# Blocks of zeros multiplied by TensorE ahead of three early steps of a fused attention and FFN kernel

**Trace summary.** One profiled execution on the slowest core, in us unless ns is written; L12 is line 12 of the kernel. 1 busy time (PEld: TensorE's weight loads), 2 busy tenths in 40 slices (PEclk: granted clock), 3 DMA queues, 4 the chain that ended last, 5 costly groups with the idle time before them and its releaser, 6 DMA issues.

```text
span 145.5 us, 3287 instructions; the slowest of 8 cores (137.4 to 145.5 us)
## 1 busy us (share of the span) xinstructions
PE 129.8 (89%) x1129; PEld 61.9 (43%) x1129; DVE 94.0 (65%) x391; ACT 96.1 (66%) x166; POOL 24.7 (17%) x39
## 2 busy tenths in 40 slices
PE   6787949999999999999999999998999679598990
PEld 2242612222232245444334443443355459386880
DVE  2764791171746754977867751679956997987641
ACT  3146795657458957787988898779694436547460
POOL 2371040002000100040241000014000150611200
PEclk9999985555589999999999999999999999999997
DMA  3840000000000231000000000000000000000111
GB/s 71 213 156 0 0 2 5 0 0 0 0 5 0 74 92 56 5 0 2 0 5 0 0 5 0 0 5 0 2 5 2 0 30 6 5 0 0 38 38 47
DMA packets 2676, 3.15 MB, mean 22 GB/s; under 512 B 352, under 2 KB 2144, under 8 KB 2656
## 3 DMA queue, kind: packets, MB, share of 16 engines
q1 hardware_dynamic: 2656, 2.91, 7.1%
HBM read 2.12 MB, written 0.79 MB: 20 GB/s over the span
## 4 chain that ended last, share of the span: by engine, by line
PE 69%; DVE 12%; ACT 8%; issue 4%; DMA 2%; POOL 2%; SPq 1%; DVEq 0%; ACTq 0%
PE banks L725 25%; PE banks L708 12%; ACT e_buf L894 6%; PE banks L736 4%; PE banks L639 3%; PE banks L813 3%; PE banks L780 2%; DMA x_all<-x 2%; PE banks L798 2%; POOL rstd L564 2%; PE banks L770 2%; PE banks L654 2%; DVE stats L950 2%; DVE xn L571 2%; PE banks L751 2%
## 5 line engine op out<-in xcount | busy, mean ns | idle before, releaser
L894 ACT ACTIVATE e_buf<-banks 128x1024 f32<-128x1024 f32 x64 | 63.7, 1029 | 18.3 <-PE banks L708 18.1
L725 PE MATMUL banks<-e_buf,v_aug 128*32 128x256 f32 x512 | 46.2, 440 | 2.0 <-issue 1.7
L708 PE MATMUL banks<-q,k 32*128 32x256 f16 x256 | 27.2, 295 | 0.5 <-ACT e_buf L894 0.4
L564 POOL TENSOR_TENSOR rstd<-var_eps,minus_half 128x2 f32<-128x2 f32 (+2 forms) x18 | 12.2, 680 | 90.5 <-DVE var_eps L963 90.4
L708 PEld LDWEIGHTS banks<-q,k 32*128 32x128 f16 x256 | 7.4, 94 | 29.4 <-issue 15.9
L725 PEld LDWEIGHTS banks<-e_buf,v_aug 128*32 128x32 f32 x512 | 11.0, 115 | 17.4 <-issue 12.3
L1086 DVE COPY u_sb<-banks 128x256 f32<-128x256 f32 x16 | 6.8, 423 | 11.3 <-PE banks L725 11.0
L571 DVE TENSOR_SCALAR xn<-x_all,mean_var,rstd 128x128 f32<-128x128 f32 x32 | 9.9, 346 | 1.2 <-POOL rstd L564 1.1
L1097 DVE SCALAR_TENSOR_TENSOR w_sel<-banks,hq 128x8 f32<-128x8 f32 x32 | 3.8, 160 | 10.1 <-PE banks L736 10.0
L950 DVE BATCH_NORM_STATS2 stats<-x_all 128x6 f32<-128x128 f32 x32 | 7.8, 282 | 2.4 <-DMA x_all<-x 2.2
L639 PE MATMUL banks<-ident,xn 128*128 128x128 f32 x32 | 7.5, 311 | 1.9 <-DVE xn L571 1.3
(11 more groups left out here) (130 smaller groups left out, 198.1 us busy)
## 6 DMA issues: line engine op xcount, KB each, us to landing
k<-halves_dram SPq DMA_DIRECT2D x8, 64.0 KB, 2.3
rest_in<-w_rest SPq DMA_DIRECT2D x1, 448.0 KB, 6.3
out<-x_all SPq DMA_DIRECT2D x3, 128.0 KB, 1.8
attn_in<-w_attn SPq DMA_DIRECT2D x1, 277.0 KB, 5.3
x_all<-x SPq DMA_DIRECT2D x2, 128.0 KB, 3.1
select_in<-select SPq DMA_DIRECT2D x1, 256.0 KB, 5.5
x_all<-x SPq DMA_DIRECT2D x1, 256.0 KB, 5.7
halves_dram<-hi SPq DMA_DIRECT2D x1, 128.0 KB, 2.3
```

What stands on the lines that cost most here:

```text
L564: nc.gpsimd.tensor_tensor(rstd[:, N.i, b, tiles], var_eps[:, N.i, b, tiles], minus_half[:, 0:len(ts)], ALU.pow).then_inc(N.pow_ready, 1)
L708: last = nc.tensor.matmul(s_buf[pair][:, h, r * u.width:(r + 1) * u.width], k16[own, u.b, q, (kt0 + r) * P:(kt0 + r + 1) * P], q16[own, u. ...
L725: last = nc.tensor.matmul(to[32 * h:32 * h + 32, 0:u.width], v_aug[:, u.b, kt, q * HQ + h, :], e_buf[:, n % E_BUFS, h, r * u.width:(r + 1) ...
L894: nc.scalar.activation(e_buf[:, n % E_BUFS, 2 * pair:2 * pair + 2, :], s_buf[pair], ACT.Exp, scale=SCALE_A / SPLIT ** 2).then_inc(HA.exp_d ...
```

**Old kernel.**

| | before |
|---|---|
| time, median of 3 runs | 149.14 us |
| the profiled execution's own time | 147.3 us |
| its span, slowest core (core 3) | 145.5 us |
| spans of the 8 cores | 137.4 to 145.5 us |
| mean granted TensorE clock, core 0 / the other seven | 0.988 / 0.923 to 0.932 |
| busy on the slowest core: TensorE, ScalarE, VectorE | 129.8, 96.1, 94.0 us |
| share of TensorE in the chain that ended last | 69% |

**Computes.**

```python
x = x + attn_hash(layernorm(x))     # 16 heads of 8, q and k are the same projection
x = x + ffn(layernorm(x))           # mixes each token with the one before it
x = x + attn_causal(layernorm(x))   # one head of 128
x = x + ffn(layernorm(x))
```

```python
qk = h @ qk_w.T + qk_b
v = h @ v_w.T + v_b
scores = einsum('bhqd,bhkd->bhqk', qkh, qkh) / sqrt(8)
scores = scores + where(hash_bit_q == hash_bit_k, 0, -10000)   # one bit per token and head
ctx = einsum('bhqk,bhkd->bhqd', softmax(scores), vh)

# ffn:
out = sigmoid(xr @ W_r.T) * (square(relu(xk @ W_k.T)) @ W_v.T)
```

**Patch.**

`keep_busy` multiplies the block of zeros into a bank that the step will then overwrite (each product starts a new sum). It is called behind the wait for the free bank and ahead of the wait for the step's operands: 2 products ahead of `pre_proj 0`, 2 ahead of `pre_sel 0`, 5 ahead of the first `pv`, none elsewhere. Beside it, the second half of a `pv` now has its slot 1.0 behind the first half everywhere, where it was 0.93 behind it in the first dozen of them; this can move single steps in the lists.

```diff
-PV_LAG, PV_START, PV_RATE, COMB_LAG = 2.97, 4.72, 0.93, 1.79
+PV_LAG, PV_START, PV_RATE, PV_GAP, COMB_LAG = 2.97, 4.72, 0.93, 1.0, 1.79
+FILL = {"pre_proj 0": 2, "pre_sel 0": 2, "pre_n2 0": 0, "pv 0": 5}
...
-            at = max(2 * n + half + PV_LAG, PV_START + PV_RATE * (2 * n + half))
+            at = max(2 * n + PV_LAG, PV_START + 2 * PV_RATE * n) + PV_GAP * half
...
+        def keep_busy(step, bank):
+            for _ in range(FILL.get(" ".join(map(str, step)), 0)):
+                nc.tensor.matmul(bank, warm[:, 0:P], warm[:], start=True, stop=True)
...
                     to = free_bank(pe, plan, step)
+                    keep_busy(step, to)
                     pe.wait_ge(*xT_at(p))
                     pe.wait_ge(w_256_ready, 1)
...
-                    to = free_bank(pe, plan, step)[:, 0:tiles * P]
+                    bank = free_bank(pe, plan, step)
+                    keep_busy(step, bank)
+                    to = bank[:, 0:tiles * P]
...
+                    g = i * NQ + q
+                    to = bank_of(plan, ("sums", g))
+                    if kt0 + half == 0:
+                        free_bank(pe, plan, ("sums", g))
+                        keep_busy(("pv", g), to)
                     pe.wait_ge(HA.exp_done, 2 * n + 2)
                     pe.wait_ge(HA.v_aug_ready if kt0 < T // 2 else HA.v_aug_rest, 2 * (u.b + 1))
-                    g = i * NQ + q
-                    if kt0 + half == 0:
-                        free_bank(pe, plan, ("sums", g))
-                    to = bank_of(plan, ("sums", g))
```

More of the change, by code:

```diff
@@ L670, in tensor_steps @@
                     by_head = free_bank(pe, plan, step, 1)
+                    keep_busy(step, by_head)
                     pe.wait_ge(HA.sq_ready, pieces_through(b))
@@ L739, in tensor_steps @@
                     N, u = FFN[step[1]], plan.rest[step[2]]
-                    turn(pe, N, u.i, u.b, u.ts, free_bank(pe, plan, step))
+                    to = free_bank(pe, plan, step)
+                    keep_busy(step, to)
+                    turn(pe, N, u.i, u.b, u.ts, to)
                 elif name == "f_k":
@@ L773, in tensor_steps @@
                     u = plan.rest[step[1]]
-                    turn(pe, CA, u.i, u.b, u.ts, free_bank(pe, plan, step))
+                    to = free_bank(pe, plan, step)
+                    keep_busy(step, to)
+                    turn(pe, CA, u.i, u.b, u.ts, to)
                 elif name in ("c_q", "c_k"):
```

**After the run.** The changed kernel took 143.53 us, the median of 4 runs (141.99 to 144.44), against 148.89 us (148.62 to 150.59, 4 runs) for the kernel before. By the medians that is 0.964. The profiled execution took 141.99 us with a span of 140.2 us, where the kernel before had 147.3 and 145.5 us.

The account below looks back on a forecast made before the run. TensorE at half clock was taken to bound the 20 us to about 40 us. Span 137.4 + 0.6 + 1 = 139 us, plus 1.8 us to execution time and up to 1.8 us more for timed runs: 141.7 us, range 139.5 to 146.0 us.

Parts of the forecast that it names:

- The strongest way to the other side: Remaining idle time or earlier gaps still drop the clock on at least one core: some 149.7 us; within 2% given 0.12.
- nothing for the five ahead of the first values: Five products of zeros take 1.1 us, fit into the 1.71 us gap and leave 0.6 us idle: no cost.
- 0.6 us for the four early ones: About 0.2 us for two products ahead of the first selection, 0.4 us for two ahead of the first projection.
- The 8.1 us: Span of 145.5 us on the slowest core against 137.4 us on core 0, put down to the clock to about 40 us.
- the 1 us by which the slowest of eight cores should lie above the good core: If all cores hold the clock, each looks like core 0 and the slowest of eight is about 1 us worse.
- the model for the sum: Core 0 of the kernel before, which kept its clock in the early gap; its 137.4 us span starts the sum.
- the 139 us predicted: Span of the changed kernel: 137.4 us of core 0, plus 0.6 us for products, plus 1 us for the slowest core.
- the middle of the prediction left 0.9 us: Timed runs above the profiled execution: they lay 1.8 us higher before; the forecast allowed 141 to 142.6 us, middle 141.7 us.

**Why the prediction was right, and by how much it was off.**

**The main cause.** Before the change TensorE idled 1.7 us ahead of the first values, and on seven of the eight cores the granted clock fell to 0.50 (1.2 GHz) in that gap or within 1 us behind it. On six of them it stayed so for 17 to 21 us, on the seventh for 10 us, though TensorE was busy nearly all that time. With five products of zeros in that gap and nothing else but the moved slots, the kernel took 143.68 us against 149.07 us, and in its trace all eight cores kept 1.00 (2.4 GHz) through the stretch. With the four early products alone it took 149.45 us and with the moved slots alone 149.95 us. With the five products issued behind the wait for the values, so that TensorE idled first, it took 149.62 us. So the five products, in the gap itself, are the whole of the gain. The Trainium skill, "TensorE: Matmul & The Clock Gate", section "What's actually happening", names two states of the clock, 1.2 and 2.4 GHz, and says that how busy TensorE has been decides between them; the trace agrees, with 1.00 and 0.50 on the fallen cores before and after the fall.

**That one core is enough.** The strongest way to the other side that the prediction named was that the clock still falls on one core, for 149.7 us. That didn't happen in the changed kernel, but the price is about right: where one core fell, with five products of 32 rows, the profiled span was 145.5 us on that core and 136.2 to 138.5 us on the other seven. That execution took 147.26 us, and two others with a single fallen core took 149.00 and 152.01 us. Which core falls is not fixed: with the moved slots alone core 6 held, with the early products alone cores 2 and 5, in the kernel before core 0. The same section of the Trainium skill says that the chip's window of observation runs freely and isn't reset when a kernel starts, and that would make it a matter of chance for each core. The runs agree that it varies from run to run, but none shows the window itself.

**The cost of the products.** The prediction gave nothing for the five ahead of the first values and 0.6 us for the four early ones. The first was right: 2.15 us from the last score products to the first values, against 2.09 us before. The second was about right on a core that starts at half speed: from the second pair of transposes to the first values it is 13.58 us (core 1 after the change) against 12.87 us (core 3 before), 0.7 us more. It was too high on one at full speed, where from the second pair of transposes to the first values it is 12.61 us (core 3 after the change) against 12.34 us (core 0 before), 0.3 us more. In the median nothing of it is left: 143.53 us with the early products and 143.68 us without.

**The 8.1 us were read too simply.** The prediction put the whole difference between the slowest core before (core 3, 145.5 us) and the good one (core 0, 137.4 us) down to this one stretch. TensorE's timeline before gives it in three parts: the first values, the first turn of the causal attention's `prob`, and a later one, on core 0 and then on core 3:

```profile
19.95 0.64 PE L725 MATMUL banks<-e_buf,v_aug 128*32 128x256 f32 x8 [1.71 <-issue]
...
78.79 0.33 PE L805 MATMUL banks<-ident,prob 128*128 128x128 f32 x1
...
125.57 0.63 PE L805 MATMUL banks<-ident,prob 128*128 128x128 f32 x4 [0.41 <-ACT prob L932]
```

```profile
21.04 1.08 PE L725 MATMUL banks<-e_buf,v_aug 128*32 128x256 f32 x8 [1.72 <-issue]
...
88.45 0.33 PE L805 MATMUL banks<-ident,prob 128*128 128x128 f32 x1
...
133.62 0.63 PE L805 MATMUL banks<-ident,prob 128*128 128x128 f32 x4 [0.41 <-ACT prob L932]
```

Core 3 is 1.09 us behind already at the first values, 9.66 us at the second line and 8.05 us at the third. So the stretch at half clock cost 8.6 us. An early delay of 1.1 us added to it, and core 0 lost 1.6 us of its lead near 120 us, where it fell to 0.50 itself and core 3 did not. That these two nearly cancel, so that the whole difference looked like the one stretch, is luck.

**The step that was mis-sized** is the 1 us by which the slowest of eight cores should lie above the good core of the kernel before (137.4 us), once the 0.6 us for the early products are added. In the profiled execution it is 2.2 us, as the slowest core took 140.2 us, and over the five executions on record the slowest core took 140.2 to 142.6 us. Within the profiled execution 3.2 us lie between the best core and the slowest: 137.0 us on core 3, 140.2 us on core 1. The trace puts them in two other places where the speed falls. The first is early. The two products ahead of the first projection, on core 1 and on core 3:

```profile
8.31 1.06 PE L646 MATMUL banks<-warm 128*128 128x512 bf16 x2
...
7.66 0.59 PE L646 MATMUL banks<-warm 128*128 128x512 bf16 x2
```

By these durations core 1 is near half speed, though the record has its clock at 1.00 there, and its first values start at 21.42 us, not 20.01: 1.4 us. The kernel before had such cores too: core 3 took 1.03 us for two products of zeros at 6.40 us where core 0 took 0.60 us. The second is near 120 us, where TensorE waits 1.17 us for ScalarE's exponential and 0.36 us for VectorE. Stretches of core 1, and then of core 3:

```profile
119.00:120.00 1.00, 0.64 (x5) 0.59 (x5) 0.96 (x4) 0.69 (x3) 0.84 (x2) 0.92 0.00 0
120.00:123.00 3.00, 3.00 (x16) 3.00 (x16) 1.52 (x5) 0.64 (x3) 0.04 (x1) 0.50 0.00 0
123.00:124.00 1.00, 1.00 (x5) 0.70 (x5) 0.89 (x4) 0.66 (x2) 0.00 (x0) 0.87 0.00 0
...
119.00:120.00 1.00, 1.00 (x11) 1.00 (x10) 0.81 (x3) 0.51 (x2) 0.00 (x0) 1.00 0.00 0
120.00:123.00 3.00, 3.00 (x18) 2.02 (x17) 2.42 (x9) 1.81 (x6) 0.66 (x1) 1.00 0.00 0
```

Core 1 enters this place 1.42 us behind core 3 (118.17 against 116.75 us, after the wait for ScalarE) and leaves it 3.06 us behind (127.25 against 124.19 us at the next such wait): 1.6 us. The same two waits left core 3 at 1.00. Together the two places make 3.0 of the 3.2 us. Core 0 of the kernel before, the model for the sum, had the late fall in its 137.4 us but not the early one. So the profiled span came out 1.2 us above the 139 us predicted; span and execution time still differ by 1.8 us (141.99 - 140.2). The timed median lies another 1.5 us above the profiled execution, where the middle of the prediction left 0.9 us. So, at 143.53 us, it lies 1.8 us above the predicted 141.7 us and inside its range of 139.5 to 146.0 us.

**What to carry to other kernels.**

Where TensorE is busy all the time, look at the granted clock and at the number of products per stretch before calling it the limit, and find the idle time just ahead of the fall: it may be short and lie off the costly stretch. Products of zeros in such a gap cost next to nothing here (0.06 us), as they stood ahead of the wait and fitted into it. Behind the wait the clock fell before or while they ran, and one core that didn't get it back was enough to lose the gain (149.62 us). With 32 rows in place of 128 they kept the clock on 35 of 40 cores, which was also too few (149.00 us). With eight cores and the slowest one counting, read the clock of every core: a remedy that saves seven cores out of eight gains next to nothing.

**What the runs showed of the hardware.**

- An idle time of 1.7 us went ahead of the loss of half of the clock, on seven of eight cores before and six or seven of eight in the two kernels that left the gap open. With 1.23 us idle behind two products of zeros all eight cores of the trace are recorded at 1.00. The fall need not lie in the gap: on core 4 of the kernel before, the values behind it started at full speed at 21.17 us (0.64 us) and only the next ones took 1.08 us.

```profile
21.17 0.64 PE L725 MATMUL banks<-e_buf,v_aug 128*32 128x256 f32 x8 [1.72 <-issue]
21.74 0.44 PE L708 MATMUL banks<-q,k 32*128 32x256 f16 x4
22.12 1.08 PE L725 MATMUL banks<-e_buf,v_aug 128*32 128x256 f32 x8
```

- The Trainium skill, "TensorE: Matmul & The Clock Gate", section "Why this matters for your kernels", warns of idle gaps between bursts of matmuls. The trace agrees that they cost the clock, but the gaps of this kernel, 1.7 us here and 1.17 and 0.36 us in the late place (where three of the eight cores of the changed kernel fell and five held), are shorter than those it warns of, and here the measurement decides.
- How long a fallen clock lasts differs from place to place. Between the score products of 32 rows and the value products of 32 columns it stayed at 0.50 for 17 to 21 us on six of seven fallen cores of the kernel before, though TensorE was hardly ever idle, and on the seventh for 10 us. In the late place, with products of 128 rows and columns, it was back in under 4 us. With five products of zeros behind the wait, issued at half clock, it was back within 3 us of the first of them on cores 1, 2 and 3, and not on core 0. What makes the difference was not tested: 32 rows against 128 was run only for holding the clock (149.00 us against 143.68 us), not for getting it back.
- The granted clock in the records can miss a fall. With two products ahead of the first values, core 3 is recorded at 1.00 from the start to 42 us, yet its products take some 1.5 to 2 times as long up to 20.6 us, and its span is 143.1 us, the longest of the eight. Two groups of its timeline, and behind them the first of these groups on core 3 of the changed kernel, where it takes 1.24 us:

```profile
8.29 1.98 PE L661 MATMUL banks<-xT_a,w 128*128 128x256 f32 x4
...
13.03 1.89 PE L682 MATMUL banks<-qk_sq,n_of 128*16 128x512 f32 x2
```

```profile
8.12 1.24 PE L661 MATMUL banks<-xT_a,w 128*128 128x256 f32 x4
```

Durations of the same group of instructions on two cores are the safer reading.
- A third level of the clock, 0.81, is on record in the profiled execution of the kernel with the five products behind the wait: on two cores in parts of the stretch from 18 to 60 us, on two others behind 100 us. The five products took 1.47 us on a core at 0.81, against 1.25 us at 1.00 and 2.29 us at 0.50.
